# Two output channels per pointwise product, corrections as matmuls, norms by transposes

## The chip, the cores and the metric

The kernel runs on one core of a Trainium2 chip. The metric is the device time of one execution, in microseconds (us). PE is TensorE, DVE is VectorE, ACT is ScalarE, POOL is GpSimd, SP is SyncE, which issues DMAs.

## The reference

The input is 16 images of 512 channels by 64 by 64 pixels. Two layers follow each other, each added to its input. `_gn` normalizes over 32 groups of 16 channels.

```python
# layer 0: nearest dictionary row, by cosine, kept where near enough
sim = einsum('bchw,nc->bnhw', f_norm, d_norm); dist = (1 - sim) * 0.5
replace_map = (min(dist) < 0.625)
out = g * (1 - replace_map) + negative_dict[argmin(dist)] * replace_map     # g = _gn(x)
x = x + out
# layer 1: sign -> 3x3 depthwise with signs -> batchnorm -> sign -> 1x1 with signs -> batchnorm
out = conv(sign(_gn(x)), sign(w_dw), groups=C); out = batchnorm(out, 1)
out = conv(sign(out), sign(w_pw));              out = batchnorm(out, 2)
x = x + out
```

## The kernel before

An image is held in `X` (two images, four chunks `k` of 128 channels). It is cut into 8 blocks of 512 pixels, and a block into four quarters `t` of 128 pixels. The program's loop has one **step** per quarter: 32 steps an image, 17 rounds of 32. In a round, layer 0 works on image p and layer 1 on image p-1; the first round has layer 0 alone, and what follows the 16th round is layer 1 of the last image. Every engine's order is written out by hand over the steps, and semaphores join the engines. An engine works in its own order, so one instruction that waits holds all behind it.

Layer 0, in each step. PE forms similarities of 128 pixels with 512 dictionary rows in `products`: 12 matmuls of 512 columns into one of two `sim` banks. It may refill a bank only after DVE's `where` of two steps earlier. DVE takes the largest 8 (`top`), their places (`where`), and for an earlier block blends (`keep`) the gathered dictionary rows, which PE has transposed into `back` (`transpose_back`, four matmuls), and adds them to `X` (`residual`). It also takes one piece of statistics of the next image (`chunk_stats`, from a streamed copy `x_next`). In the last step of a block (t = 3) PE sums squares over channels (`norms`, with the data as the stationary operand and a column of ones), DVE copies the four columns (`take_norm`), PE spreads the earlier block's 0/1 mask over `misc` (`spread_kept`, which waits for `take_norm`), and DVE decides for the block (`choose`, four small instructions). Then POOL issues four indirect DMAs (`gather`) for the rows that were chosen. ACT makes the normalized values, their f16 high part and squares; POOL makes the f16 low part (`low`) and adds the squares (`add_squares`).

Layer 1 has 16 units an image (`u` of 4 row bands, chunk `k` of 4), each with the upper and the lower half image packed in one number: BASE * upper + lower. `UNITS` gives a unit every even step. PE does 9 matmuls of 512 columns (`depthwise`) into one of two `dwp` banks. One step later DVE rounds the lower half off (`round_lower`) and subtracts it in the bank (`take_lower_off`); ACT takes two signs a step later (`mids`). When four units of a band are there, `PRODUCTS` gives eight pointwise products, two in every odd step: four matmuls each into one of two `pwp` banks (m % 2), for one half and 128 output channels. One step later DVE multiplies and adds the result to `X` (`finish`), and POOL has added the batchnorm bias to `X` before (`add_bias`). SP stores what is finished, loads the image after next in its place, and streams `x_next`, in one queue.

```python
STEPS = NB * NT            # 32 steps an image
UNITS = by_step((unit_step(q, i), (q, i)) for q in range(NI) for i in range(CS))
```

## Time and profile before

| | us |
|---|---|
| median of three executions | 2742.99 (2741.64 to 2746.07) |
| profiled execution, its own time | 2744.24 |
| profiled execution, its span from first to last instruction | 2742.4 |
| busy in the span: PE / DVE / POOL / ACT | 2656.1 / 2472.9 / 2194.0 / 2101.0 |
| granted TensorE clock, mean | 0.999 |

Busy times are unions of the instructions' spans. Two DVE instructions in a row overlap by a little under 0.1 us, and matmuls of 512 columns are drawn 0.38 us long though the next starts after about 0.215 us, so what an instruction takes of its engine is read from start to start.

### The profile page before, as it was taken

What the parts mean: (1) busy time and instruction counts of PE and PEld (TensorE: products, weight loads), DVE (VectorE), ACT (ScalarE), POOL (GpSimd) and SP (SyncE); (2) the same over time, 40 slices, a digit from 0 to 9 for tenths busy, and PEclk for the clock granted to TensorE, in tenths of its full rate; (3) what the DMA queues carried; (4) which work ended last, traced back from release to release, by engine and by line L of the source; (5) the groups of instructions that cost most, each with busy time, mean ns of one, the idle gap of its engine ahead of it and who ended that gap; (6) DMA issues with size and microseconds to landing.
All of it is one profiled execution on the core that took longest, in us unless ns stands there. A gap on an engine that the chain in (4) does not pass through costs nothing.

```text
span 2742.4 us, 45760 instructions
## 1 busy us (share of the span) xinstructions
PE 2656.1 (97%) x14192; PEld 1412.1 (51%) x14192; DVE 2472.9 (90%) x5575; ACT 2101.0 (77%) x3270; POOL 2194.0 (80%) x2189
## 2 busy tenths in 40 slices
PE   3989999999999999999999999999999999999989
PEld 1445555555555555555555555555555555555543
DVE  6998999899999999999989999999999989988877
ACT  5777787787878778787777778788787777878765
POOL 2878888788888888888888888887888888888865
PEclk9999999999999999999999999999999999999999
DMA  8344566556656555665665655665665665644334
GB/s 299 97 132 132 202 205 205 198 192 213 214 188 212 200 203 198 221 204 185 215 208 191 227 197 196 205 215 185 215 214 186 210 209 196 206 161 149 122 117 154
DMA packets 244676, 526.29 MB, mean 192 GB/s; under 512 B 22209, under 2 KB 22209, under 8 KB 244418
## 3 DMA queue, kind: packets, MB, share of 16 engines
q1 hardware_dynamic: 201792, 389.07, 39.8%
q0 software_dynamic: 40960, 134.25, 16.5%
q8 instruction: 116, 1.90, 0.3%
q14 instruction: 126, 1.03, 0.1%
q10 hardware_dynamic: 1682, 0.04, 0.0%
HBM read 389.06 MB, written 135.27 MB: 191 GB/s over the span
## 4 chain that ended last, share of the span: by engine, by line
PE 84%; DVE 6%; issue 3%; POOL 3%; DMA 2%; ACT 2%; SPq 0%; ACTq 0%; DVEq 0%; POOLq 0%
PE dwp L945 16%; PE pwp L957 15%; PE sim L901 14%; PE sim L903 14%; PE sim L902 14%; PE back L925 7%; PE misc L887 3%; DMA x_next<-in_x 2%; POOL rows L427 1%; DVE bn L648 1%; PE misc L914 1%; DVE X L773 1%; DVE X L751 1%; POOL g_lo L394 1%; DVE back L743 1%
## 5 line engine op out<-in xcount | busy, mean ns | idle before, releaser
L901 PE MATMUL sim<-dT_hi,g_hi 128*128 128x512 f16 x2048 | 776.1, 379 | 18.5 <-POOL g_lo L394 13.3
L903 PE MATMUL sim<-dT_hi,g_lo 128*128 128x512 f16 x2048 | 776.6, 379 | 0.0
L902 PE MATMUL sim<-dT_lo,g_hi 128*128 128x512 f16 x2048 | 776.5, 379 | 0.0
L516 ACT ACTIVATE sq_ring<-X,aff_q 128x512 f32<-128x512 f32 x512 | 411.9, 805 | 455.0 <-POOL sq_sum L387 455.0
L394 POOL TENSOR_TENSOR g_lo<-g_ring,g_hi 128x512 f16<-128x512 f32 x512 | 594.6, 1161 | 203.8 <-ACT g_hi L511 201.2
L427 POOL DMA_INDIRECT rows<-table,row_at x512 | 494.0, 965 | 254.3 <-DVE row_at L735 119.2
L945 PE MATMUL dwp<-plane,diag 128*128 128x512 bf16 x2304 | 547.3, 382 | 7.7 <-POOL plane L417 6.3
L716 DVE MAX8 tops<-sim 128x8 f32<-128x512 f32 x512 | 354.9, 693 | 149.4 <-PE sim L903 148.8
L957 PE MATMUL pwp<-mid,pw 128*128 128x512 fp8e4 x2048 | 483.8, 379 | 0.4 <-ACT mid L553 0.4
L503 ACT ACTIVATE g_ring<-X,aff_g 128x512 f32<-128x512 f32 x512 | 411.5, 804 | 79.0 <-POOL g_lo L394 77.3
L523 ACT ACTIVATE g_sel<-X,aff 128x512 f32<-128x512 f32 x512 | 411.1, 803 | 20.4 <-DVE back L743 20.0
L743 DVE COPY_PREDICATED back<-misc,g_sel 128x512 f32<-128x512 int32 x512 | 350.9, 685 | 15.7 <-PE back L925 7.0
L773 DVE SCALAR_TENSOR_TENSOR X<-pwp,bn_i,X 128x512 f32<-128x512 f32 x512 | 358.9, 739 | 6.5 <-PE pwp L957 4.2
L721 DVE FIND_INDEX8 top_at<-tops,sim 128x8 uint32<-128x512 f32 x512 | 353.3, 690 | 0.0
L945 PEld LDWEIGHTS dwp<-plane,diag 128*128 128x128 fp8e4 x2304 | 223.5, 97 | 234.8 <-POOL plane L417 7.8
L751 DVE SCALAR_TENSOR_TENSOR X<-back,X 128x512 f32<-128x512 f32 x512 | 343.8, 672 | 0.2
L901 PEld LDWEIGHTS sim<-dT_hi,g_hi 128*128 128x128 f16 x2048 | 213.1, 104 | 246.0 <-issue 21.6
L541 ACT ACTIVATE halves<-X,neg_mean 128x512 bf16<-128x512 f32 (+5 forms) x512 | 338.4, 709 | 0.0
L417 POOL TENSOR_TENSOR plane<-halves 128x512 bf16<-128x512 bf16 (+2 forms) x256 | 296.8, 1159 | 47.8 <-ACT halves L541 37.5
L648 DVE BATCH_NORM_STATS2 bn<-x_next 128x6 f32<-128x512 f32 x448 | 308.3, 688 | 23.8 <-DMA x_next<-in_x 23.2
L387 POOL TENSOR_TENSOR sq_sum<-sq_sum,sq_ring 128x512 f32<-128x512 f32 x256 | 325.4, 1271 | 1.1 <-ACT sq_ring L516 0.9
L903 PEld LDWEIGHTS sim<-dT_hi,g_lo 128*128 128x128 f16 x2048 | 200.0, 98 | 242.6 <-issue 1.0
(92 smaller groups left out, 3354.3 us busy)
## 6 DMA issues: line engine op xcount, KB each, us to landing
x_next<-in_x SPq DMA_DIRECT2D x448, 256.0 KB, 5.8
X<-in_x SPq DMA_DIRECT2D x96, 1024.0 KB, 6.8
out<-X SPq DMA_DIRECT2D x96, 1024.0 KB, 6.1
X<-in_x SPq DMA_DIRECT2D x64, 512.0 KB, 5.8
out<-X SPq DMA_DIRECT2D x64, 512.0 KB, 3.5
rows<-table,row_at POOLq DMA_INDIRECT x512, 5.6
rows<-in_L_conv_negative_dict SPq DMA_DIRECT2D x1, 1024.0 KB, 6.0
X<-in_L_conv_w_pw SPq DMA_DIRECT2D x1, 1024.0 KB, 8.9
```

Source lines behind the costliest of these rows:

```text
L394: pool.tensor_tensor(g_lo[:, g % 2, k], g_ring[:, k % 2], g_hi[:, g % 2, k], ALU.subtract).then_inc(lo_ok, 1)
L427: pool.indirect_dma_start(rows[:, g % 2, t, :], None, table[:, :], bass.IndirectOffsetOnAxis(row_at[:, g % 2, t:t + 1], 0)).then_inc(gathe ...
L503: a.activation(g_ring[:, k % 2], X[:, slot(g), k, px(b)], ACT.Identity, bias=aff_g[:, slot(g), 1, k:k + 1], scale=aff_g[:, slot(g), 0, k:k ...
L516: a.activation(sq_ring[:, k % 2], X[:, slot(g), k, block_px(g)], ACT.Square, bias=aff_q[:, slot(g), 1, k:k + 1], scale=aff_q[:, slot(g), 0 ...
L523: a.activation(g_sel[:, k % 2], X[:, slot(g), k, block_px(g)], ACT.Identity, bias=aff[:, slot(g), 1, k:k + 1], scale=aff[:, slot(g), 0, k: ...
L743: v.copy_predicated(back[:], misc[:].bitcast(I32), g_sel[:, k % 2]).then_inc(sel_ok, 1)
L773: v.scalar_tensor_tensor(xv, pwp[m % 2][:], bn_i[:, 1, n:n + 1], xv, ALU.mult, ALU.add).then_inc(out_ok, 1)
L901: t_.matmul(sim[t % 2][:], g_h, dT_hi[:, k], start=(k == 0), stop=False)
L902: t_.matmul(sim[t % 2][:], g_h, dT_lo[:, k], start=False, stop=False)
L903: last = t_.matmul(sim[t % 2][:], g_l, dT_hi[:, k], start=False, stop=(k == KC - 1))
L945: last = t_.matmul(dwp[i % 2][:], diag[:, k, tap], plane[:, k, dy:dy + ROWS, dx:dx + W], start=(tap == 0), stop=(tap == 8))
L957: last = t_.matmul(pwp[m % 2][:], pw[:, k, n * P:(n + 1) * P], mid[:, u % 2, k, m // KC], start=(k == 0), stop=(k == KC - 1))
```

## The change

In layer 1, `pw` now holds two weights in one f16 number: the sign for output chunk 2j plus 1/1024 of the sign for chunk 2j+1. One product of four matmuls gives both channels, so an image has 16 pairs `(q, u, m)` (4 bands, m of 4: half m // 2, slot j = m % 2) where it had 32 products. `SPLITS`: DVE rounds the sum to its whole part `whole` (f16, in SBUF) one step after the product (`split_pair`), and PE subtracts `whole` in the bank with one matmul against minus the identity (`take_whole_off`). `SECOND_ADDS`: DVE adds the rest, times 1024, from the bank to `X` (`add_second`), another step later. `FIRST_ADDS`: DVE adds `whole` to `X` (`add_first`), with both of its inputs in SBUF. The subtraction of the lower half in `dwp` becomes one matmul of PE as well, and `lower` is fp8. `round_at` is the constant of the rounding, with a correction that a few set-up instructions work out (`rounding_points`).

In layer 0, `norms` are four transposes into the whole of `misc`, which DVE sums (`reduce_sum` instead of a copy of four columns); `choose` has three small instructions instead of four, and the zero row stands at the end of the table. Stores are placed two steps later, and so are the loads behind them. Small set-up tiles share the memory of `sq_sum`.

```diff
@@ -62,6 +62,7 @@
+PACK = 1024.0
@@ -84,10 +85,16 @@
 def product_step(q, u, m):
 
     if q < NI - 2 or (q < NI - 1 and u < NU - 1):
-        return STEPS * (q + 1) + 9 + 2 * KC * (u + 1) + m // 2 * 2
+        return STEPS * (q + 1) + 9 + 2 * KC * (u + 1) + 2 * m
     if q < NI - 1:
-        return STEPS * NI + 8 + m // 4
-    return STEPS * NI + 9 + KC * (u + 1) + m // 2
+        return STEPS * NI + 8 + m
+    return STEPS * NI + 9 + KC * (u + 1) + m
+
+
+def first_add_step(q, u, m):
+
+    step = product_step(q, u, m)
+    return step + (3 if step < STEPS * NI + 8 and m % 2 == 0 else 1)
+PAIRS = [(q, u, m) for q in range(NI) for u in range(NU) for m in range(KC)]
+PRODUCTS = by_step((product_step(*pair), pair) for pair in PAIRS)
+SPLITS = by_step((product_step(*pair) + 1, pair) for pair in PAIRS)
+FIRST_ADDS = by_step((first_add_step(*pair), pair) for pair in PAIRS)
+SECOND_ADDS = by_step((product_step(*pair) + 2, pair) for pair in PAIRS)
...
-        lower = sb("lower", [P, 2, BP], BF16)
+        lower = sb("lower", [P, 2, BP], FP8)
+        whole = sb("whole", [P, 2, BP], FP16)
-        pw = sb("pw", [P, KC, C], FP8)
+        pw = sb("pw", [P, KC, 2, P], FP16)
-        ones = sb("ones", [P, 1], FP32)
+        minus16 = sb("minus16", [P, P], FP16)
...
-                sp.wait_ge(out_ok, 2 + q * (2 * CS) + (2 * KC * (b % NU) + KC * (b // NU) + (i + 1) * n))
+                done = q * CS + KC * (b % NU) + 2 * (b // NU) + (i + 1) * n // 2
+                sp.wait_ge(first_ok, done)
+                sp.wait_ge(second_ok, done)
...
-            ready = [(product_step(q, b % NU, KC * (b // NU) + (i + 1) * (KC // PARTS[b]) - 1) + 1, (q, b, i))
+            ready = [(product_step(q, b % NU, 2 * (b // NU) + (i + 1) * 2 // PARTS[b] - 1) + 3, (q, b, i))
...
+            v.tensor_scalar(bn_packed[:], bn_i[:, 1, :], PACK, None, ALU.mult)
+            v.scalar_tensor_tensor(pw[:].rearrange("p k j c -> p (k j) c"), sign_pairs[:, :, 1], 1.0 / PACK,
+                                   sign_pairs[:, :, 0], ALU.mult, ALU.add)
+            v.tensor_tensor(sign_products, sign_pairs[:, :, 1], sign_pairs[:, :, 0],
+                            ALU.mult).then_inc(overlap_in, 1)
+
+            def rounding_points():
+
+                dve.wait_ge(overlap_mm, 1)
+                then(v.tensor_scalar(overlap, pwp[0][:, 0:2], 0.5, None, ALU.mult))
+                then(v.tensor_scalar(nearest, overlap, ROUND, ROUND, ALU.add, ALU.subtract))
+                then(v.tensor_tensor(odd_half, overlap, nearest, ALU.subtract))
+                then(v.scalar_tensor_tensor(odd, odd_half, 4.0, odd_half, ALU.mult, ALU.mult))
+                v.tensor_scalar(round_at[:], odd, ROUND, None, ALU.add).then_inc(weights_ok, 1)
...
-                v.tensor_copy(n2[:, g % 2], misc[:, 0:NT]).then_inc(norm_used, 1)
+                v.reduce_sum(n2[:, g % 2], misc[:].rearrange("p (t c) -> p t c", t=NT), AX.X).then_inc(norm_used, 1)
...
-                dve.wait_ge(pick, 4 * g + 1)
-                v.scalar_tensor_tensor(taken[:], q_min[:], Q_FACTOR, n2[:, s], ALU.mult,
-                                       ALU.is_lt).then_inc(pick, 1)
-                dve.wait_ge(pick, 4 * g + 2)
-                v.tensor_scalar(kept[:, s], taken[:], -1.0, 1.0, ALU.mult, ALU.add).then_inc(pick, 1)
-                v.scalar_tensor_tensor(row_at[:, s], top_at[:, s, :, 0], 1.0, taken[:], ALU.add,
-                                       ALU.mult).then_inc(pick, 1)
+                dve.wait_ge(pick, 3 * g + 1)
+                v.scalar_tensor_tensor(kept[:, s], q_min[:], Q_FACTOR, n2[:, s], ALU.mult,
+                                       ALU.is_ge).then_inc(pick, 1)
+                dve.wait_ge(pick, 3 * g + 2)
+                v.scalar_tensor_tensor(row_at[:, s], kept[:, s], float(ND), top_at[:, s, :, 0], ALU.mult,
+                                       ALU.max).then_inc(pick, 1)
...
-                v.tensor_scalar(lower[:, i % 2], dwp[i % 2][:], ROUND, ROUND, ALU.add,
-                                ALU.subtract).then_inc(lower_ok, 1)
-
-            def take_lower_off(q, i):
-
-                dve.wait_ge(lower_ok, q * CS + i + 1)
-                v.tensor_tensor(dwp[i % 2][:], dwp[i % 2][:], lower[:, i % 2],
-                                ALU.subtract).then_inc(upper_ok, 1)
-
-            def finish(q, u, m):
-
-                n = m % KC
-                dve.wait_ge(pw_ok, 2 * CS * q + 2 * KC * u + m + 1)
-                dve.wait_ge(bias_ok, q * CS + KC * u + n + 1)
-                xv = X[:, q % 2, n, px(u + m // KC * NU)]
-                v.scalar_tensor_tensor(xv, pwp[m % 2][:], bn_i[:, 1, n:n + 1], xv, ALU.mult,
-                                       ALU.add).then_inc(out_ok, 1)
+                v.tensor_scalar(lower[:, i % 2], dwp[i % 2][:], ROUND, ROUND, ALU.add, ALU.subtract,
+                                saturate=False).then_inc(lower_ok, 1)
+
+            def split_pair(q, u, m):
+
+                n, j = q * CS + KC * u + m, m % 2
+                dve.wait_ge(pw_ok, n + 1)
+                at_least(dve, first_ok, n - 1)
+                at_least(dve, rest_ok, n - 1)
+                v.tensor_scalar(whole[:, j], pwp[j][:], round_at[:, j:j + 1], round_at[:, j:j + 1], ALU.add,
+                                ALU.subtract).then_inc(whole_ok, 1)
+
+            def add_first(q, u, m):
+
+                n, k = q * CS + KC * u + m, 2 * (m % 2)
+                dve.wait_ge(whole_ok, n + 1)
+                dve.wait_ge(bias_ok, q * CS + KC * u + k + 1)
+                xv = X[:, q % 2, k, px(u + m // 2 * NU)]
+                v.scalar_tensor_tensor(xv, whole[:, m % 2], bn_i[:, 1, k:k + 1], xv, ALU.mult,
+                                       ALU.add).then_inc(first_ok, 1)
+
+            def add_second(q, u, m):
+
+                n, k = q * CS + KC * u + m, 2 * (m % 2) + 1
+                dve.wait_ge(rest_ok, n + 1)
+                dve.wait_ge(bias_ok, q * CS + KC * u + k + 1)
+                xv = X[:, q % 2, k, px(u + m // 2 * NU)]
+                v.scalar_tensor_tensor(xv, pwp[m % 2][:], bn_packed[:, k:k + 1], xv, ALU.mult,
+                                       ALU.add).then_inc(second_ok, 1)
...
-                for q, u, m in PRODUCTS.get(step - 1, []):
-                    finish(q, u, m)
-                for q, i in UNITS.get(step - 1, []):
-                    take_lower_off(q, i)
+                for q, u, m in SPLITS.get(step, []):
+                    split_pair(q, u, m)
+                for q, u, m in SECOND_ADDS.get(step, []):
+                    add_second(q, u, m)
...
+                for q, u, m in FIRST_ADDS.get(step, [])[:1]:
+                    add_first(q, u, m)
                 if returned(step):
                     residual(*returned(step))
+                for q, u, m in FIRST_ADDS.get(step, [])[1:]:
+                    add_first(q, u, m)
...
-                    last = t_.matmul(misc[:, t:t + 1], sq_sum[:, g % 2, t * P:(t + 1) * P], ones[:],
-                                     start=True, stop=True)
+                    last = t_.transpose(misc[:, t * P:(t + 1) * P], sq_sum[:, g % 2, t * P:(t + 1) * P],
+                                        ident[:])
...
+            def take_lower_off(q, i):
+                pe.wait_ge(lower_ok, q * CS + i + 1)
+                t_.matmul(dwp[i % 2][:], minus16[:], lower[:, i % 2], start=False, stop=True,
+                          skip_group_check=True).then_inc(upper_ok, 1)
             def pointwise(q, u, m):
 
-                n = m % KC
+                n, j = q * CS + KC * u + m, m % 2
                 if m == 0:
                     pe.wait_ge(mid_ok, 2 * (q * CS + KC * (u + 1)))
-                pe.wait_ge(out_ok, 2 * CS * q + 2 * KC * u + m + 1)
+                at_least(pe, second_ok, n - 1)
                 for k in range(KC):
-                    last = t_.matmul(pwp[m % 2][:], pw[:, k, n * P:(n + 1) * P],
-                                     mid[:, u % 2, k, m // KC], start=(k == 0), stop=(k == KC - 1))
+                    last = t_.matmul(pwp[j][:], pw[:, k, j], mid[:, u % 2, k, m // 2], start=(k == 0),
+                                     stop=(k == KC - 1))
                 last.then_inc(pw_ok, 1)
 
+            def take_whole_off(q, u, m):
+                pe.wait_ge(whole_ok, q * CS + KC * u + m + 1)
+                t_.matmul(pwp[m % 2][:], minus16[:], whole[:, m % 2], start=False, stop=True,
+                          skip_group_check=True).then_inc(rest_ok, 1)
...
+            pe.wait_ge(overlap_in, 1)
+            for j in range(2):
+                for k in range(KC):
+                    last = t_.matmul(pwp[0][:, j:j + 1], sign_products[:, 2 * k + j], ones16[:], start=(k == 0),
+                                     stop=(k == KC - 1))
+            last.then_inc(overlap_mm, 1)
...
+                for q, i in UNITS.get(step - 1, []):
+                    take_lower_off(q, i)
+                for q, u, m in SPLITS.get(step, []):
+                    take_whole_off(q, u, m)
```

How the order moves, on DVE. Before, from the end of t = 3 (its `residual`, L751) through t = 0 to the start of t = 1, in a round with layer 1:

```order
L751 SCALAR_TENSOR_TENSOR X,x_sums<-back,X 128x512
L729 SCALAR_TENSOR_TENSOR q_min<-tops 128x4
L731 SCALAR_TENSOR_TENSOR taken<-q_min,n 128x4
L734 TENSOR_SCALAR kept<-taken 128x4
L735 SCALAR_TENSOR_TENSOR row_at<-top_at,taken 128x4
L648 BN_STATS bn<-x_next 128x6
L773 SCALAR_TENSOR_TENSOR X<-pwp,bn_i,X 128x512 x2
L716 MAX tops<-sim 128x8
L743 COPY_PREDICATED back<-misc,g_sel 128x512
L721 MAX_INDEX top_at<-tops,sim 128x8
L751 SCALAR_TENSOR_TENSOR X,x_sums<-back,X 128x512
L648 BN_STATS bn<-x_next 128x6
```

The same place after the change (L808 is `split_pair`, L817 `add_first`, L792 `residual`):

```order
L776 SCALAR_TENSOR_TENSOR row_at<-kept,top_at 128x4
L690 BN_STATS bn<-x_next 128x6
L808 TENSOR_SCALAR whole<-pwp,round_at 128x512
L758 MAX tops<-sim 128x8
L784 COPY_PREDICATED back<-misc,g_sel 128x512
L763 MAX_INDEX top_at<-tops,sim 128x8
L817 SCALAR_TENSOR_TENSOR X<-whole,bn_i,X 128x512
L792 SCALAR_TENSOR_TENSOR X,x_sums<-back,X 128x512
L817 SCALAR_TENSOR_TENSOR X<-whole,bn_i,X 128x512
L690 BN_STATS bn<-x_next 128x6
```

Two adds from `pwp` ahead of `top` become one split ahead of it, and both first adds of the block stand at t = 0, on either side of `residual`.

DVE in t = 3 after the change, which before had `round_lower` and `take_lower_off`, a copy of 128x4 and then the same (L799 is `round_lower`, L826 `add_second`, L753 `take_norm`):

```order
L799 TENSOR_SCALAR lower<-dwp 128x512
L826 SCALAR_TENSOR_TENSOR X<-pwp,bn_packed,X 128x512
L753 TENSOR_REDUCE n<-misc 128x4
L758 MAX tops<-sim 128x8
L784 COPY_PREDICATED back<-misc,g_sel 128x512
L763 MAX_INDEX top_at<-tops,sim 128x8
L792 SCALAR_TENSOR_TENSOR X,x_sums<-back,X 128x512
L771 SCALAR_TENSOR_TENSOR q_min<-tops 128x4
L773 SCALAR_TENSOR_TENSOR kept<-q_min,n 128x4
L776 SCALAR_TENSOR_TENSOR row_at<-kept,top_at 128x4
```

A large sum stands ahead of `top` where a small copy stood.

On PE, the end of a step t = 3 before (L957 is `pointwise`, L914 `spread_kept`, L925 `transpose_back`):

```order
L901 MATMUL sim<-dT_hi,g_hi 128x512
L902 MATMUL sim<-dT_lo,g_hi 128x512
L903 MATMUL sim<-dT_hi,g_lo 128x512
L914 MATMUL misc<-ident,kept 128x128 x4
L925 MATMUL back<-ident,rows 128x128 x4
L957 MATMUL pwp<-mid,pw 128x512 x8
```

and after (L1020 is `pointwise`, L1010 the new `take_lower_off`):

```order
L959 MATMUL sim<-dT_hi,g_hi 128x512
L960 MATMUL sim<-dT_lo,g_hi 128x512
L961 MATMUL sim<-dT_hi,g_lo 128x512
L972 MATMUL misc<-ident,kept 128x128 x4
L983 MATMUL back<-ident,rows 128x128 x4
L1020 MATMUL pwp<-mid,pw 128x512 x4
L1010 MATMUL dwp<-lower,minus 128x512
```

Eight matmuls of 512 columns become five. In even steps the nine of `depthwise` are followed by one more, `take_whole_off`.

## Rows read from the trace of the kernel before

**Rows 1.** Busy time, share of the span and instructions of each engine, from the page.
```profile
PE 2656.1 (97%) x14192; PEld 1412.1 (51%) x14192; DVE 2472.9 (90%) x5575; ACT 2101.0 (77%) x3270; POOL 2194.0 (80%) x2189
```

**Rows 2.** Stretches by round: length, busy time (instructions), then PE clock, DMA.
```profile
56.70:172.60 115.90, 105.40 (x583) 56.37 (x581) 106.39 (x263) 84.87 (x127) 94.80 (x86) 1.00 0.32 96
172.60:326.20 153.60, 147.00 (x794) 78.80 (x793) 138.49 (x324) 121.89 (x189) 128.40 (x124) 0.99 0.46 151
326.20:2314.00 1987.80, 1978.08 (x10633) 1058.79 (x10631) 1839.77 (x4165) 1557.83 (x2414) 1641.89 (x1633) 1.00 0.60 204
2314.00:2478.00 164.00, 164.00 (x884) 87.92 (x882) 144.69 (x333) 129.03 (x201) 136.54 (x136) 1.00 0.53 180
2478.00:2637.70 159.70, 159.54 (x856) 84.94 (x855) 132.72 (x287) 120.38 (x186) 128.87 (x130) 1.00 0.41 139
2637.70:2742.40 104.70, 91.75 (x423) 39.98 (x420) 75.54 (x123) 59.44 (x92) 53.66 (x66) 0.98 0.38 141
```

**Rows 3.** DVE by line in 326.2 to 2314 us: busy, mean ns, idle before.
```profile
L716 DVE MAX8 tops<-sim 128x8 f32<-128x512 f32 x384 | 266.2, 693 | 94.0 <-PE sim L903 93.6
L648 DVE BATCH_NORM_STATS2 bn<-x_next 128x6 f32<-128x512 f32 x384 | 264.3, 688 | 23.8 <-DMA x_next<-in_x 23.2
L711 DVE COPY n<-misc 128x4 f32<-128x4 f32 x96 | 14.9, 156 | 0.0
```

**Rows 4.** PE in order of time, one step t = 3: start, length.
```profile
1001.83 0.38 PE L901 MATMUL sim<-dT_hi,g_hi 128*128 128x512 f16 x1
...
1003.12 0.95 PE L887 MATMUL misc<-ones,sq_sum 128*128 128x1 f32 x8
1003.93 0.38 PE L901 MATMUL sim<-dT_hi,g_hi 128*128 128x512 f16 x1
...
1005.45 0.60 PE L925 MATMUL back<-ident,rows 128*128 128x128 f32 x4
1005.89 1.89 PE L957 MATMUL pwp<-mid,pw 128*128 128x512 fp8e4 x8
1007.62 0.38 PE L901 MATMUL sim<-dT_hi,g_hi 128*128 128x512 f16 x1
```

**Rows 5.** DVE in order of time, two instructions of layer 1.
```profile
1002.71 0.68 DVE L758 TENSOR_SCALAR lower<-dwp 128x512 bf16<-128x512 f32 x1
1003.42 0.70 DVE L764 TENSOR_TENSOR dwp<-dwp,lower 128x512 f32<-128x512 f32 x1
```

**Rows 6.** DVE in order of time, from `choose` through a step t = 0.
```profile
1008.75 0.15 DVE L735 SCALAR_TENSOR_TENSOR row_at<-top_at,taken 128x4 uint32<-128x4 uint32 x1
...
1009.42 1.39 DVE L773 SCALAR_TENSOR_TENSOR X<-pwp,bn_i,X 128x512 f32<-128x512 f32 x2
1010.73 0.69 DVE L716 MAX8 tops<-sim 128x8 f32<-128x512 f32 x1
...
1013.20 0.69 DVE L648 BATCH_NORM_STATS2 bn<-x_next 128x6 f32<-128x512 f32 x1
1013.80 0.67 DVE L758 TENSOR_SCALAR lower<-dwp 128x512 bf16<-128x512 f32 x1
```

**Rows 7.** POOL in order of time, the same stretch.
```profile
1009.17 1.02 POOL L427 DMA_INDIRECT rows<-table,row_at  x1 [0.75 <-DVE row_at L735]
...
1013.00 0.95 POOL L427 DMA_INDIRECT rows<-table,row_at  x1 [0.30 <-issue]
1013.97 1.17 POOL L394 TENSOR_TENSOR g_lo<-g_ring,g_hi 128x512 f16<-128x512 f32 x1
```

**Rows 8.** DVE in order of time, a `choose` of another block.
```profile
1028.92 1.13 DVE L731 SCALAR_TENSOR_TENSOR taken<-q_min,n 128x4 f32<-128x4 f32 x1
1030.09 0.17 DVE L734 TENSOR_SCALAR kept<-taken 128x4 bf16<-128x4 f32 x1
```

**Rows 9.** POOL in order of time, the same stretch.
```profile
1028.74 1.30 POOL L417 TENSOR_TENSOR plane<-halves 128x576 bf16<-128x576 bf16 x1 [2.07 <-ACT halves L541]
```

**Rows 10.** One line of DVE over the span: length in ns, min/median/max.
```profile
L731 DVE SCALAR_TENSOR_TENSOR taken<-q_min,n x128: 161/164/1203, 67.1 to 2640.6; 128x4 f32<-128x4 f32 x128
```

**Rows 11.** Who waited for whom, the whole span: us in total, times, longest.
```profile
POOL g_lo L394 <- ACT g_hi L511: 201.2, 243, 45.1
POOL rows L427 <- DVE row_at L735: 119.2, 116, 8.0
POOL rows L427 <- issue: 105.8, 348, 0.3
PE misc L914 <- DVE n L711: 8.4, 10, 1.1
```

96 lines of the change are left out of this document (54 added, 42 removed).

## The prediction

> **What bounds the kernel now.** I read the totals first: PE is busy 97% of the span, DVE 90%, POOL 80%, ACT 77% [rows 1]. A share does not say who waits for whom, so next come the rounds [rows 2]. Twelve rounds, from 326.2 to 2314 us, are alike: 384 `top`s lie in them, 32 to a round [rows 3], so a round lasts 1987.8 / 12 = 165.65 us. In it PE is busy 164.8, DVE 153.3, POOL 136.8. DVE's largest idle time there, 94 us or 7.8 a round, ends with PE's similarities [rows 3]. PE has the round, and DVE is the next bound, only 12 us behind. In the first stretch (layer 0 alone, 115.9 us) the two are about even, 105.4 and 106.4, and in the last two full ones DVE has less statistics to take: 144.7 and 132.7 against 164.0 and 159.5 on PE [rows 2].
>
> **What PE gets.** From start to start, six matmuls of 512 columns take 1003.12 - 1001.83 = 1.29 us, 0.215 each; eight pointwise ones take 1.73 us, four transposes 0.44, and one `norms` 0.81 [rows 4]. Per round:
> - 128 pointwise matmuls become 64: -13.8 us.
> - 16 corrections in `dwp` and 16 in `pwp`, one matmul of 512 columns each: +6.9 us.
> - `norms`, 8 times: four transposes of the same kind as in `transpose_back`, 0.44 for 0.81: -3.0 us.
>
> No f16 weight against an fp8 stream stands in the trace; f16 and fp8 weights both run at 0.215 [rows 4], and I take that. Sum -9.9: PE needs 154.9 us a round.
>
> **What DVE gets.** Start to start, an add from PSUM takes (1010.73 - 1009.42) / 2 = 0.655, and `chunk_stats` 0.60 [rows 6]. `round_lower` takes 0.71 because the subtraction behind it waits for it, and the subtraction takes 0.61 by its form, as any 512-element read of PSUM [rows 5]. Per round:
> - 32 `finish`: -21.0; 16 subtractions: -9.8; 16 `round_lower` no longer waited for at once: -1.7.
> - 16 splits, with a scalar per partition as in the adds, 0.65: +10.4; 16 second adds: +10.5.
> - 16 first adds: +10.5, if nothing holds them.
> - `take_norm`, 8 times: it copied 4 columns in 0.16 [rows 3], and now sums 512 from PSUM. Bounds: nothing added below, a whole 512-element read above, 0.61 for some 0.07 that the copy held. It reads 512 elements, so I take the upper end: +4.4.
> - `choose` has one small instruction less but one more wait inside: -0.2.
>
> Sum +3.1: DVE needs 156.4 us a round. The kernel therefore changes its bound: PE 154.9, DVE 156.4. The round cannot follow PE down to 154.9.
>
> **What two engines that close cost each other.** Today PE idles 0.8 us a round since DVE has time to spare. With both full, each wait is paid. I walked one block of four steps by these rows. DVE is 1.9 us into step t = 3 when `take_norm` ends (0.60 + 0.655 + 0.61). PE's `spread_kept` waits for that, and its transposes follow, 0.66 together; DVE does `top` (0.61) meanwhile and then waits for them about 0.2 to 0.3 us. This wait exists before, 8.4 us in the span [rows 11], where DVE came early. I put 0.25 on each of 8 blocks: 2.0 a round. PE's new waits for DVE cost nothing: `take_whole_off` stands last in PE's step and needs a split that DVE makes at the start of its step; if it were late, the next similarities would be. `take_lower_off` likewise has a whole step, and the ACT sign that waits for it follows one step later.
>
> **The first adds against POOL.** This is the disputed price. A DVE instruction with two inputs in SBUF stands in the trace only in small form. `taken<-q_min,n` takes 164 ns as a rule and up to 1203 [rows 10]. In one such case it starts at 1028.92, while POOL's `pack` runs from 1028.74 to 1030.04, and ends at 1030.05 [rows 8, 9]: it sat out POOL's whole instruction. The adds and `keep` have one input in PSUM, and never did this. The first adds are the first large instructions with both inputs in SBUF. The Trainium skill (SBUF — State Buffer, "SBUF: two separate sides") says the pair of ports that DVE and GpSimd share is an exclusive lock, taken by a DVE instruction with two SBUF inputs against a GpSimd one that reads SBUF, and that the loser waits for the whole instruction; on `taken` the trace agrees with 1.13 us for 0.16; read to hold for gathers too it would give the 2790 of the second rival, read for POOL's arithmetic alone the sum here. Where do they land? Both stand at t = 0, when POOL issues gathers. After `row_at` the gathers run from 0.27 to 5.05 us [rows 6, 7]. By the durations above the first of them starts at 3.0 and the second at 4.3 us, 0.75 us before POOL's `low` comes. No row shows whether a gather holds the ports. If it doesn't, the first is free, and the second is caught when a wait has pushed DVE by over 0.75 us; I take one block in four at about 1.1 us (`low` is 1.17 long), 0.25 a block, 2.0 a round. Below it is nothing, above it both are caught in every block, 2.3 a block.
>
> So a round is 156.4 + 2.0 + 2.0 = 160.4 us, 5.2 less than now. POOL has 136.8 busy and some 6.6 between gathers (105.8 us in 16 rounds [rows 11]); 16 instructions pushed back by 0.65 add 10.4, in all 154, below the round.
>
> **The sum,** against the profiled execution's own 2744.24 us (1.3 above the median):
> - twelve like rounds: -62.
> - 2314 to 2478: DVE 144.7 + 3.1 is below PE's 154.1: -8. 2478 to 2637.7: PE sets it: -9.
> - 172.6 to 326.2, PE 147 and DVE 138.5, some of layer 1: -5.
> - first stretch: DVE +4.4, PE -3, the two were even: +2.5.
> - set-up: two DVE instructions of 1024 elements between the scales and the first statistics, on DVE's path, about 1.1 each by twice the 512-element reads, 0.7 at least, and a small one: +2.4. `rounding_points` lies under PE's first products, +1.1 at most.
> - the end, layer 1 alone: a unit on PE is nine matmuls, eight products (3.66 us), then nine, four and two (3.23), 16 times -6.9; the last pixels go through split, matmul and add, +1.3: -5.
>
> In all -84: 2660 profiled, 2659 beside the median. SP's stores come two steps later in its queue. Behind a store that waits there stands the next `x_next`, for which DVE already waits 23.2 us [rows 3]; I leave that as it is, and at worst it gives 2 us a round.
>
> **Rivals.**
> - *DVE alone sets the round, nothing added* (156.4): 4 us a round more, on twelve rounds and part of two, about 2608. For it: the second add has its margin. Against it: PE and DVE within 1% of each other, joined by two banks.
> - *The second first add is always caught behind `low`.* One mechanism: DVE reaches it after 5.05 us. It needs only 0.75 us of delay at t = 0, which a wait for `keep`'s inputs could give each time. Price 1.16 for the 0.25 assumed, on about 104 blocks: +95, 2754, slower. It decides from 0.8 us a block (84 / 104) over my figure. If gathers hold the ports as well, the first is caught too (0.95 of each 1.25 us is a gather [rows 7], 0.36 on average) and pushes the second into `low`: about 2790.
> - *Something between*: gathers catch only the part in progress, 0.36 twice a block: +75, about 2735. Or POOL, at 154 plus its waits for `high` (201 us in the span, 12 a round [rows 11]), paces the round at 164 to 166: 2710 to 2745.
> - *The exchange brings nothing*: if f16 weights with an fp8 stream took twice 0.215, pointwise would take back 13.8 us and the round 168; each row of mixed types speaks against it.
>
> **Numbers.** Forecast case, 2625 to 2700: 0.60. DVE alone, below 2625: 0.08. Between, 2700 to 2737: 0.12; within 0.2% (5.5 us, what a measurement tells from no change), 2737 to 2749: 0.05. Slower: 0.15. Faster is 0.80. The range 2620 to 2750 leaves out part of the second case and most of the slower one.
>
> **What would show it.** PE in a like round about 155 us busy and no longer full; DVE over 155 and idle under 3 for PE's similarities; start to start 0.44 us for `norms` and 0.215 for every matmul. The first adds' lengths tell the dispute: about 0.7 us for both, or a second one that runs to 1.8 and ends with POOL's `low`; gathers longer than 0.95 where a first add lies over them. The prediction fails if the first adds are long in most blocks, if `take_norm` makes PE wait over 0.5 us a block, or if POOL has no idle time left.

## The result and the profile after

The changed kernel takes 2869.72 us (median of four executions, 2865.77 to 2877.44) against 2743.89 for the kernel before (four, 2741.64 to 2746.07) on the same chip. The ratio is 1.0462, interval 1.0437 to 1.0487. It is slower, where I had forecast 2660. In what follows, "round" is one of the twelve like rounds unless another is named.

The totals of the kernel after, from the page: busy time, share of the span and instructions of each engine, against [rows 1].

```profile
PE 2568.9 (90%) x13176; PEld 1297.7 (45%) x13176; DVE 2681.4 (94%) x5454; ACT 2104.1 (73%) x3270; POOL 2221.8 (78%) x2190
```

DVE has fewer instructions than before (5454 for 5575) and is busy 208 us longer. The stretches of the kernel after, by round, cut where those of [rows 2] are: length, busy time (instructions) of PE, PEld, DVE, ACT and POOL, then PE clock, DMA share and GB/s.

```profile
58.10:173.60 115.50, 103.13 (x551) 52.63 (x549) 108.46 (x255) 84.85 (x127) 94.32 (x86) 1.00 0.32 96
173.60:325.90 152.30, 140.56 (x747) 72.95 (x746) 137.63 (x309) 120.04 (x187) 127.91 (x122) 1.00 0.48 153
325.90:2419.60 2093.70, 1915.95 (x9866) 971.54 (x9866) 2022.89 (x4069) 1560.98 (x2413) 1665.32 (x1632) 0.98 0.60 193
2419.60:2588.40 168.80, 159.36 (x821) 81.51 (x821) 157.77 (x325) 129.36 (x201) 137.19 (x136) 0.97 0.54 175
2588.40:2746.30 157.90, 152.18 (x798) 78.17 (x796) 134.60 (x281) 121.61 (x188) 130.96 (x131) 1.00 0.45 141
2746.30:2865.60 119.30, 86.62 (x368) 35.26 (x365) 81.65 (x128) 59.76 (x93) 55.26 (x66) 0.91 0.34 124
```

A round is now 2093.7 / 12 = 174.5 us where it was 165.65, and 160.4 was forecast. The twelve of them are 105.9 us longer, of 123.2 in the whole span; the end behind the last `top` is another 14.6 (119.3 for 104.7), and the rest is 2.7. PE is busy 159.7 a round: its work went down, and it is no longer full. DVE is busy 168.6 a round where 156.4 was worked out. So DVE is the bound, as forecast, but 12 us fuller than its work. Its lines in the twelve rounds, against [rows 3]: busy, mean ns, idle before them.

```profile
L817 DVE SCALAR_TENSOR_TENSOR X<-whole,bn_i,X 128x512 f32<-128x512 f16 x192 | 305.4, 1591 | 0.0
L758 DVE MAX8 tops<-sim 128x8 f32<-128x512 f32 x384 | 264.7, 689 | 18.6 <-PE sim L961 18.1
...
L690 DVE BATCH_NORM_STATS2 bn<-x_next 128x6 f32<-128x512 f32 x384 | 263.3, 686 | 8.0 <-DMA x_next<-in_x 8.0
...
L826 DVE SCALAR_TENSOR_TENSOR X<-pwp,bn_packed,X 128x512 f32<-128x512 f32 x192 | 142.0, 739 | 0.0
```

DVE's idle time for PE's similarities is down from 94 us to 18.6, 1.6 a round, as it should be where DVE is the bound. L817, the first add, is drawn 1591 ns on average; L826, the second add, has the same size and form with an input in PSUM instead, and takes 739. The reader should look at such a pair first: same work, twice the time, so something holds it. The lengths of the first adds over the span (min/median/max in ns):

```profile
L817 DVE SCALAR_TENSOR_TENSOR X<-whole,bn_i,X x256: 730/744/8385, 266.4 to 2860.8; 128x512 f32<-128x512 f16 x128
```

The median is short. Each block of the second layer has two first adds. Of the 128 that stand ahead of `residual`, 126 take under 0.8 us. Of the 128 behind it, 44 take 2.4 us and 13 take 8.4, one in each of thirteen rounds; two in the last image take 1.0 and 1.5, and the other 69 are short. Over 0.74 each, the 57 held ones lose 173.1 us, 3.04 each. One of the 2.4 us kind, DVE in order of time:

```profile
1004.56 0.73 DVE L817 SCALAR_TENSOR_TENSOR X<-whole,bn_i,X 128x512 f32<-128x512 f16 x1
...
1005.82 2.42 DVE L817 SCALAR_TENSOR_TENSOR X<-whole,bn_i,X 128x512 f32<-128x512 f16 x1
```

and POOL in the same stretch:

```profile
1004.30 0.95 POOL L454 DMA_INDIRECT rows<-table,row_at  x1 [0.30 <-issue]
1005.55 0.95 POOL L454 DMA_INDIRECT rows<-table,row_at  x1 [0.30 <-issue]
1006.52 1.16 POOL L421 TENSOR_TENSOR g_lo<-g_ring,g_hi 128x512 f16<-128x512 f32 x1
1007.62 0.77 POOL L440 COPY plane<-plane 128x132 bf16<-128x132 bf16 x1
```

The first add of the pair runs through a gather (1004.30 to 1005.25) in 0.73 us: a running gather does not hold it. The second is drawn from 1005.82, 0.27 us into the last gather and 0.70 before `low` (L421). It comes to its end 0.56 us after `low` does, most of its own 0.74, so only then did most of it run. It was held before `low` ran, and all through it. POOL's small copy stands right behind `low` and is stretched too, from 0.29 us as a rule to 0.77: there DVE had the turn first.

The place of an add decides sharply. 58 second adds begin under the last gather of their block. The 57 that begin 0.26 to 0.29 us into it are held. This one begins 0.25 us into it, 0.72 ahead of `low`, and is not; first DVE, then POOL:

```profile
2010.50 0.75 DVE L817 SCALAR_TENSOR_TENSOR X<-whole,bn_i,X 128x512 f32<-128x512 f16 x1
```

```profile
2010.25 0.95 POOL L454 DMA_INDIRECT rows<-table,row_at  x1 [0.30 <-issue]
2011.22 1.16 POOL L421 TENSOR_TENSOR g_lo<-g_ring,g_hi 128x512 f16<-128x512 f32 x1
```

One of the long kind, DVE first:

```profile
1090.42 8.37 DVE L817 SCALAR_TENSOR_TENSOR X<-whole,bn_i,X 128x512 f32<-128x512 f16 x1
```

and POOL beside it:

```profile
1090.14 0.95 POOL L454 DMA_INDIRECT rows<-table,row_at  x1 [0.30 <-issue]
1091.10 1.17 POOL L421 TENSOR_TENSOR g_lo<-g_ring,g_hi 128x512 f16<-128x512 f32 x1
1092.21 1.28 POOL L444 TENSOR_TENSOR plane<-halves 128x576 bf16<-128x576 bf16 x1
1093.44 1.26 POOL L414 TENSOR_TENSOR sq_sum<-sq_sum,sq_ring 128x512 f32<-128x512 f32 x1
1094.66 1.15 POOL L421 TENSOR_TENSOR g_lo<-g_ring,g_hi 128x512 f16<-128x512 f32 x1
1095.79 1.22 POOL L430 TENSOR_SCALAR X<-X,bn_b 128x1152 f32<-128x1152 f32 x1
1096.99 1.25 POOL L414 TENSOR_TENSOR sq_sum<-sq_ring 128x512 f32<-128x512 f32 x1
```

Six POOL instructions follow each other without a gap, and DVE gets no turn between any two of them. It finishes at 1098.79, 0.55 behind the sixth.

Such a hold costs on PE too. The stretch from 1095.5 to 1105.6 us, which begins during it, with the columns of the stretches above, and three rows of PE in it:

```profile
1095.50:1105.60 10.10, 5.55 (x14) 2.05 (x15) 8.93 (x12) 5.94 (x10) 4.97 (x5) 0.50 0.67 222
```

```profile
1100.05 0.61 PE L1010 MATMUL dwp<-lower,minus 128*128 128x512 fp8e4 x1 [7.90 <-DVE lower L799]
1100.45 0.63 PE L959 MATMUL sim<-dT_hi,g_hi 128*128 128x512 f16 x1
1100.87 0.63 PE L960 MATMUL sim<-dT_lo,g_hi 128*128 128x512 f16 x1
```

PE stands 7.90 us for the held DVE, and the granted clock falls to 0.50, the lower of its two levels; matmuls of 512 columns then start 0.43 us apart instead of 0.215. In the twelve rounds this happens twelve times, each time during one of the long holds, and lasts 89 us in all. In the kernel before it does not happen in these rounds.

The largest wait of PE in the kernel after, over the span (us in total, times, longest):

```profile
PE dwp L1010 <- DVE lower L799: 145.1, 58, 7.9
```

PE's new idle time comes mostly before L1010, `take_lower_off`, which I had given "a whole step": with DVE held for up to 7.6 us it is not enough.

### The profile page after: what moved, and what is told of

Its sections match the earlier page's. It is cut to its first block, busy times and chain, and to the rows that moved or that the text cites. A ratio compares the mean times of both kernels' runs of the same rounds, so it can differ in the third digit from the quotient of the medians.

```text
span 2865.6 us, 44023 instructions
## 1 busy us (share of the span) xinstructions
PE 2568.9 (90%) x13176; PEld 1297.7 (45%) x13176; DVE 2681.4 (94%) x5454; ACT 2104.1 (73%) x3270; POOL 2221.8 (78%) x2190
## 4 chain that ended last, share of the span: by engine, by line
DVE 39%; PE 34%; issue 16%; POOL 6%; ACT 4%; DMA 1%; DVEq 0%; ACTq 0%; SPq 0%; POOLq 0%
PE dwp L1003 8%; DVE X L792 6%; PE sim L959 5%; PE sim L960 5%; PE sim L961 5%; DVE bn L690 5%; DVE X L817 5%; DVE back L784 5%; DVE tops L758 4%; PE back L983 3%; PE pwp L1020 3%; DVE X L826 3%; DVE lower L799 3%; POOL rows L454 2%; DVE whole L808 2%
## 5 line engine op out<-in xcount | busy, mean ns | idle before, releaser
L959 PE MATMUL sim<-dT_hi,g_hi 128*128 128x512 f16 x2048 | 786.1, 384 | 24.0 <-POOL g_lo L421 18.4
L421 POOL TENSOR_TENSOR g_lo<-g_ring,g_hi 128x512 f16<-128x512 f32 x512 | 594.1, 1160 | 267.2 <-ACT g_hi L540 264.7
L960 PE MATMUL sim<-dT_lo,g_hi 128*128 128x512 f16 x2048 | 785.4, 383 | 0.0
L454 POOL DMA_INDIRECT rows<-table,row_at x512 | 500.7, 978 | 287.2 <-DVE row_at L776 164.3
L817 DVE SCALAR_TENSOR_TENSOR X<-whole,bn_i,X 128x512 f32<-128x512 f16 x256 | 364.3, 1423 | 0.0
L792 DVE SCALAR_TENSOR_TENSOR X<-back,X 128x512 f32<-128x512 f32 x512 | 344.8, 673 | 0.2
L1003 PEld LDWEIGHTS dwp<-plane,diag 128*128 128x128 fp8e4 x2304 | 219.6, 97 | 254.4 <-issue 18.6
L983 PE MATMUL back<-ident,rows 128*128 128x128 f32 x2048 | 312.8, 275 | 14.9 <-DVE X L792 6.9
L959 PEld LDWEIGHTS sim<-dT_hi,g_hi 128*128 128x128 f16 x2048 | 204.4, 100 | 253.2 <-issue 44.5
L540 ACT ACTIVATE g_hi<-g_ring 128x512 f16<-128x512 f32 x512 | 315.7, 617 | 0.4
```

The lines of the kernel that those rows point to most:

```text
L421: pool.tensor_tensor(g_lo[:, g % 2, k], g_ring[:, k % 2], g_hi[:, g % 2, k], ALU.subtract).then_inc(lo_ok, 1)
L454: pool.indirect_dma_start(rows[:, g % 2, t, :], None, table[:, :], bass.IndirectOffsetOnAxis(row_at[:, g % 2, t:t + 1], 0)).then_inc(gathe ...
L792: v.scalar_tensor_tensor(xv, back[:], 1.0, xv, ALU.mult, ALU.add, accum_out=x_sums[:, k, g % NB:g % NB + 1]).then_inc(x1_ok, 1)
L817: v.scalar_tensor_tensor(xv, whole[:, m % 2], bn_i[:, 1, k:k + 1], xv, ALU.mult, ALU.add).then_inc(first_ok, 1)
L959: t_.matmul(sim[t % 2][:], g_h, dT_hi[:, k], start=(k == 0), stop=False)
L960: t_.matmul(sim[t % 2][:], g_h, dT_lo[:, k], start=False, stop=False)
```

## The experiments

**The first adds.** Theory A: `low`, next in POOL's order behind the last gather, holds the second first add of a pair. Three kernels take the meeting away in three ways: the add earlier, its operand out of SBUF, POOL later.

Both first adds ahead of the residual:

```diff
-                for q, u, m in FIRST_ADDS.get(step, [])[:1]:
+                for q, u, m in FIRST_ADDS.get(step, []):
                     add_first(q, u, m)
...
                     residual(*returned(step))
-                for q, u, m in FIRST_ADDS.get(step, [])[1:]:
-                    add_first(q, u, m)
```

> Both first adds ahead of the residual, so the second starts about 3.7 us after row_at instead of 4.35, before the low of POOL is next in its queue. Theory A (a first add is shut out by an SBUF instruction of POOL that stands queued behind the last gather; 57 adds held, 174 us in all): the holds vanish, both adds 0.73 to 0.75 us, round 160 to 162, time 2670 to 2700. Theory B (a gather that is running holds the add): the second add lies under the last gather here too and stays held, time 2820 to 2870. Theory C (the holds are not what sets the time, the hand-overs between PE and DVE are): adds short, time still over 2800.

Measured: 2795.76 us (2791.63 to 2800.31), kernel before 2741.62 beside it, ratio 1.0193 (1.0173 to 1.0213).

The first adds read the bank `misc` in PSUM where they read `whole` in SBUF; everything else stays, so the sums of layer 1 hold other numbers:

```diff
-                v.scalar_tensor_tensor(xv, whole[:, m % 2], bn_i[:, 1, k:k + 1], xv, ALU.mult,
+                v.scalar_tensor_tensor(xv, misc[:], bn_i[:, 1, k:k + 1], xv, ALU.mult,
```

> The first adds read the mask bank in PSUM instead of the whole part in SBUF, so the sums of layer 1 are other numbers; length, place and waits are as in the changed kernel. Theories A and B: no add is held, all 0.74 us, time 2670 to 2700. Theory C: adds short, time over 2800.

Measured: 2782.26 (2780.86 to 2785.66), ratio 1.0145 (1.0129 to 1.0162).

POOL waits with `low` of a step t = 0 until the step's first adds are done:

```diff
+                    added = sum(len(v) for at, v in FIRST_ADDS.items() if at <= step)
+                    if t == 0 and step < STEPS * NI:
+                        at_least(pool, first_ok, added)
                     low(g + 1, t)
```

> POOL waits for the first adds of the step before the low of t = 0; the order of DVE is that of the changed kernel. Theory A: the low is not in line behind the gather, the second add takes 0.75 us though the last gather runs beneath it, POOL loses 0.1 to 0.3 us a block, time 2670 to 2710. Theory B: the add waits for the gather to end at least, 1.2 to 1.5 us each, time 2700 to 2760. Theory C: over 2800.

Measured: 2791.49 (2788.55 to 2794.57), ratio 1.0183 (1.0166 to 1.02).

All three end nearly all of the holds. The first adds with both ahead of the residual, over the span (min/median/max in ns):

```profile
L817 DVE SCALAR_TENSOR_TENSOR X<-whole,bn_i,X x256: 724/739/1297, 266.8 to 2792.5; 128x512 f32<-128x512 f16 x128
```

The longest is 1297 ns, and 751 from PSUM and 1619 with POOL waiting, where it was 8385. Adds of more than 0.8 us lose 1.3, 0 and 1.1 us in total over 0.74 each, where they lost 175.2. With POOL waiting, the same meeting can be seen without `low`. DVE in order of time:

```profile
1001.90 0.74 DVE L820 SCALAR_TENSOR_TENSOR X<-whole,bn_i,X 128x512 f32<-128x512 f16 x1
```

and POOL in that stretch:

```profile
1001.63 0.95 POOL L454 DMA_INDIRECT rows<-table,row_at  x1 [0.30 <-issue]
1002.72 1.15 POOL L421 TENSOR_TENSOR g_lo<-g_ring,g_hi 128x512 f16<-128x512 f32 x1
```

The add starts 0.27 us after the last gather began, as in the held case (1005.55 and 1005.82), and takes 0.74 instead of 2.42. All 58 second adds that begin 0.25 to 0.29 us into the last gather of this kernel are short. The gather is the same; what differs is that `low` was not free to go. So it is the SBUF instruction next in line that shuts DVE out, and not the gather. Theory A holds for the holds, but the kernels win back only 74 to 87 us of the 2870, and were expected near 2685. All three forecasts of the time missed, by 81 to 96 us: a second cause of similar size remains.

The gathers are not free of DVE either. Their lengths (min/median/max in ns) with both adds ahead of the residual, then with the adds from PSUM:

```profile
L454 POOL DMA_INDIRECT rows<-table,row_at x512: 942/951/1500, 70.0 to 2688.4; - x171
L454 POOL DMA_INDIRECT rows<-table,row_at x512: 942/947/1177, 70.5 to 2675.0; - x171
```

In the first of the two, 104 gathers take 1.15 to 1.50 us, each with a first add over a part of it, and they cost POOL 34 us. In the kernel after there are 22, and with the adds from PSUM none (its 1177 ns is a gather at 70.5 us, ahead of layer 1). So an add from SBUF goes through a running gather unharmed, and at some places the gather waits for the add.

**Norms alone.** The kernel before, with this edit only:

```diff
-                v.tensor_copy(n2[:, g % 2], misc[:, 0:NT]).then_inc(norm_used, 1)
+                v.reduce_sum(n2[:, g % 2], misc[:].rearrange("p (t c) -> p t c", t=NT), AX.X).then_inc(norm_used, 1)
...
-                    last = t_.matmul(misc[:, t:t + 1], sq_sum[:, g % 2, t * P:(t + 1) * P], ones[:],
-                                     start=True, stop=True)
+                    last = t_.transpose(misc[:, t * P:(t + 1) * P], sq_sum[:, g % 2, t * P:(t + 1) * P],
+                                        ident[:])
```

> The kernel before with the norms alone changed: four transposes and a sum over 512 elements. By the prediction's rows PE has 3.0 us a round less and stays the bound, DVE 4.4 more: -0.37 us x 128 blocks = -47, time 2695 to 2705, if the sum hides on DVE. Rival: the spread of the mask waits for the longer sum, about 0.2 to 0.4 us a block, and eats it: 2725 to 2745.

Measured: 2737.03 (2727.93 to 2740.16, ten executions), ratio 0.9982 (0.9972 to 0.9992). Where PE is the bound, 3.0 us less on it should give 47 us over the kernel, and gives 5. Its waits over 330 to 2330 us:

```profile
PE misc L914 <- DVE n L711: 28.3, 35, 2.0
```

PE's wait for `n` was 8.4 in the whole span [rows 11]. PE reaches `spread_kept` sooner and DVE's piece is longer, so about 20 of the 36 us that twelve rounds should give become a wait. Where the rest goes these rows do not show.

**The second cause.** The waits of statistics, over the span, with both first adds ahead of the residual (us, times, longest):

```profile
DVE bn L690 <- DMA x_next<-in_x: 86.2, 25, 5.5
```

It is 85.3 with the adds from PSUM and 82.7 with POOL waiting, 25 times each, 23.2 before [rows 3] and only 8.0 in the kernel after. This is Theory D, and the term that I had left at "at worst 2 us a round": it takes over when the holds go. SP's queue and DVE where it happens, in the first of the three kernels; SP in order of time:

```profile
1065.38 0.40 SPq L354 DMA_DIRECT2D out<-X  x1
1065.82 0.47 SPq L338 DMA_DIRECT2D X<-in_x  x1
1066.34 1.88 SPq L344 DMA_DIRECT2D x_next<-in_x  x2
```

DVE in order of time:

```profile
1075.78 0.69 DVE L690 BATCH_NORM_STATS2 bn<-x_next 128x6 f32<-128x512 f32 x1 [4.83 <-DMA x_next<-in_x]
```

A store waits at the head of the queue for an add of its own step; behind it stand a load of `X` and two pieces of `x_next`, which go out together. The statistics that wait for such a piece start 9.4 us after that issue, and DVE has stood 4.83 us of them. With both first adds early, SP's order alone is changed:

```diff
             for step in range(TOTAL):
+                for p, n in STATS.get(step + 1, []):
+                    if p > 1:
+                        stream(p, n)
                 for q, b, i in stores.get(step, []):
...
-                for p, n in STATS.get(step + 1, []):
-                    if p > 1:
-                        stream(p, n)
```

> The kernel with both first adds ahead of the residual (2796 us), and in SP's queue the streamed copy of a step stands ahead of the stores and loads of that step. Theory D (in the last band a store waits in SP's queue for a first add of its own step and holds the next x_next behind it; DVE then stands 4.5 us at step 13 and 2.3 us at step 17 of each round): the two waits go, 6.8 us x 13 rounds, time 2705 to 2730. Rival E (the transfers themselves collide, so order in the queue does not matter): 2780 to 2800.

Measured: 2726.01 (2725.65 to 2728.24), kernel before 2740.02 beside it, ratio 0.9945 (0.9924 to 0.9966): 70 us less. The same row of this kernel:

```profile
DVE bn L690 <- DMA x_next<-in_x: 5.7, 8, 1.8
```

81 us of waiting went, and 70 us of time. With the waits the falls of the clock went as well: nine in the twelve rounds before this edit, each 3.4 or 6.8 us long, and none after it. The kernel before with that order alone (the same diff) is the cross-check:

> The kernel before, with the streamed copies ahead of stores and loads in SP's queue. DVE waits 23 us for them there, about 2 a round, and PE sets the round: no change, within 5 us of the kernel before. If DVE's waits reach PE: up to 20 us faster.

Measured: 2733.34 (2731.02 to 2733.72), ratio 0.9964 (0.995 to 0.9977). There it is worth 9 us. So most of the price of the order belongs to the change; that it is the stores two steps later, and not a DVE that is now the bound, was not tested apart.

**The norms in the changed kernel.** First the old norms (ones column and copy) in the kernel with streams first:

```diff
-                v.reduce_sum(n2[:, g % 2], misc[:].rearrange("p (t c) -> p t c", t=NT), AX.X).then_inc(norm_used, 1)
+                v.tensor_copy(n2[:, g % 2], misc[:, 0:NT]).then_inc(norm_used, 1)
...
-                    last = t_.transpose(misc[:, t * P:(t + 1) * P], sq_sum[:, g % 2, t * P:(t + 1) * P],
-                                        ident[:])
+                    last = t_.matmul(misc[:, t:t + 1], sq_sum[:, g % 2, t * P:(t + 1) * P], ones[:],
+                                     start=True, stop=True)
```

> The kernel of the run before with the norms as they were, a column of ones and a copy of four columns. If DVE sets the round, it has 8 x 0.53 = 4.3 us less of it and PE 3.0 more (157.9): 2.5 to 4 us a round less than the run before, 30 to 60 us faster than it. If PE's own waits set it, no faster or up to 20 us slower.

Measured: 2712.01 (2709.47 to 2713.07), ratio 0.9888 (0.9867 to 0.9909): 14 us less than with transposes. In this place the norms by transposes are a loss, half of what I expected or less: with the old ones PE is busy 1969.93 of 2000 us and takes over at 162.3 a round, for 163.5. Then the transposes again, but made and taken at the end of the step t = 2:

```diff
                 if g < BLOCKS:
-                    if t == NT - 1:
-                        take_norm(g)
                     top(g, t)
...
                     chunk_stats(p_n, n)
+                if g < BLOCKS and t == NT - 2:
+                    take_norm(g)
...
-                    if t == NT - 1:
-                        norms(g)
                     products(g, t, range(KC // 2, KC))
...
+                if g < BLOCKS and t == NT - 2:
+                    norms(g)
```

> As the run with streams first, and PE makes the norms at the end of step t = 2 and DVE sums them at the end of t = 2, so the spread of the mask no longer waits for a sum that DVE makes just ahead of top. If the wait of top to keep and of PE's spread (3.1 + 1.5 us of DVE a round) comes from that order: 3 to 4.5 us a round less, time 2650 to 2690. If DVE's own work sets the round whatever the order: within 10 us of the run with streams first.

Measured: 2700.66 (2699.89 to 2701.2), ratio 0.985 (0.983 to 0.987): 25 us less than with streams first alone, 11 above the range that I had given. PE's wait at `spread_kept` in 330 to 2330 us, with streams first:

```profile
PE misc L970 <- DVE n L753: 36.6, 64, 2.4
```

and with the norms a step earlier too:

```profile
PE misc L970 <- DVE n L753: 1.3, 3, 0.8
```

The wait is gone. The same move in the kernel before with norms by transposes:

> The kernel before with the norms alone changed, as the run that gave 2737, but made and summed at the end of step t = 2. The term of the prediction was -47 for this part. If PE's wait for the sum ate it (92 us of waits in 2000): 2695 to 2710. If DVE at 158 beside PE at 162 eats it whatever the order: 2725 to 2740.

Measured: 2715.61 (2715.45 to 2720.83), kernel before 2743.55 beside it, ratio 0.9899 (0.9882 to 0.9915). The transposes alone gave 5 us, and moved they give 28: still short of 47. By the rows of before DVE then needs 153.3 + 4.4 = 157.7 a round and PE 161.8, close together, so I read the rest as their waits for each other. A part of it stands in the waits of 330 to 2330 us:

```profile
PE misc L887 <- DVE back L743: 15.2, 13, 2.9
```

`norms` (L887) write `misc`, and a step earlier they must wait until `keep` (L743) has read it. The rest was not tested.

**The last image.** Behind the last `top` layer 1 runs alone, and a unit takes 4.16 us where I had 3.23. The loop, in the kernel after, first PE in order of time:

```profile
2801.95 0.38 PE L1010 MATMUL dwp<-lower,minus 128*128 128x512 fp8e4 x1
2803.29 2.12 PE L1003 MATMUL dwp<-plane,diag 128*128 128x512 bf16 x9 [0.96 <-ACT mid L582]
2805.25 1.02 PE L1020 MATMUL pwp<-mid,pw 128*128 128x512 fp8e4 x4
2806.11 0.38 PE L1010 MATMUL dwp<-lower,minus 128*128 128x512 fp8e4 x1
```

then DVE:

```profile
2801.29 0.69 DVE L799 TENSOR_SCALAR lower<-dwp 128x512 fp8e4<-128x512 f32 x1 [1.95 <-PE dwp L1003]
...
2805.45 0.69 DVE L799 TENSOR_SCALAR lower<-dwp 128x512 fp8e4<-128x512 f32 x1 [1.70 <-PE dwp L1003]
```

From one `round_lower` or depthwise to the next is 4.16 us. A unit's correction L1010 stands behind the next unit's depthwise and the pointwise product in PE's order; ACT can only then take the upper sign, and that frees the bank for the depthwise after. Two ways to shorten this. One puts the depthwise behind both:

```diff
+                last_image = step >= STEPS * NI + 8
+                if not last_image:
+                    for q, i in UNITS.get(step, []):
+                        depthwise(q, i)
...
                         take_lower_off(q, i)
+                if last_image:
+                    for q, i in UNITS.get(step, []):
+                        depthwise(q, i)
```

> As the run with the norms a step earlier (2701 us), and for the last image alone PE makes the subtraction of the lower half ahead of the next depthwise instead of behind it. Theory F (at the end a unit goes round nine matmuls, four, the subtraction, ACT's sign and back to the bank, 4.16 us where PE has 3.23 of work): 0.7 to 0.9 us a unit less, 10 to 15 us, time 2686 to 2692. Rival: ACT or DVE sets the end, no more than 3 us.

Measured: 2735.47 (2730.8 to 2742.01, ten), ratio 0.9977 (0.9966 to 0.9987): 35 us more than without it, a miss. The end is 149 us long instead of 117: now the pointwise product, which waits for DVE's second add out of its bank, stands ahead of the depthwise, and a unit takes 5.4 us, or 7.3 where the clock falls in it. PE is busy 101.1 us there for work that was drawn 84.8 before, at a mean granted clock of 0.82 for 0.92, so a part of the 32 us is the clock and not the order. In the same kernel, the old norms in the earlier place (the diff of the old norms above, on this kernel):

> As the run before in this call, with the norms by a column of ones and a copy of four columns, both still a step earlier. DVE has 4.3 us a round less (154), PE 3.0 more (158): if DVE is the bound at 161.3 now, PE takes over at 158 to 160, 20 to 45 us faster than the run before: 2650 to 2670. If the transposes are a gain in this place, slower than it.

Measured: 2765.25 (2759.14 to 2770.85), ratio 1.0084 (1.0062 to 1.0105). I had expected 20 to 45 us less, and it is 30 more than with transposes. 7 of them lie in the end (156 for 149 us), 11 in the first two rounds, where the granted clock is 0.96 and 0.97, and 11 in the twelve. In these a round is 162.2 us with the old norms, as in the first place (162.3); with transposes it is 161.3, where it was 163.5 in the first place. So the earlier place helps the transposes and leaves the old norms as they were, and which of the two wins depends on the place. Why the clock falls in the first rounds of this kernel was not tested. The other way for the end moves only the correction to the head of PE's step:

```diff
+                last_image = step >= STEPS * NI + 8
+                if last_image:
+                    for q, i in UNITS.get(step - 1, []):
+                        take_lower_off(q, i)
                 for q, i in UNITS.get(step, []):
...
-                for q, i in UNITS.get(step - 1, []):
-                    take_lower_off(q, i)
+                if not last_image:
+                    for q, i in UNITS.get(step - 1, []):
+                        take_lower_off(q, i)
```

> As the run with the norms a step earlier (2701 us), and for the last image PE makes the subtraction of the lower half at the head of its step, ahead of the next depthwise, instead of behind it; the pointwise products stay behind the depthwise. ACT's sign then runs under the nine matmuls. If the loop PE, ACT, PE sets the end (4.16 us a unit against 3.23 of PE work): 8 to 14 us faster, 2687 to 2693. If the loop over DVE's second add sets it (5.4 us a unit in the run with the products first): within 3 us of 2701.

Measured: 2692.76 (2689.89 to 2693.91), kernel before 2742.19 beside it, ratio 0.9817 (0.9803 to 0.983). This is the best version: the change, with both first adds ahead of the residual, streams first on SP, norms a step earlier and this order in the last image. It beats the kernel before by 1.8%. Its stretches, columns as above:

```profile
330.00:2260.00 1930.00, 1889.07 (x9840) 961.10 (x9839) 1896.78 (x4057) 1549.42 (x2406) 1663.81 (x1627) 1.00 0.62 209
2260.00:2420.00 160.00, 155.96 (x816) 79.70 (x814) 151.31 (x322) 127.24 (x199) 137.71 (x135) 1.00 0.58 191
2420.00:2580.00 160.00, 153.42 (x800) 78.68 (x799) 137.97 (x287) 124.38 (x192) 135.69 (x136) 1.00 0.44 139
```

DVE is busy 1896.78 of 1930 us, 98.3%: this is now a kernel bound by DVE, as the prediction had it, with PE at 97.9% close behind.

## Why the prediction was wrong

From the kernel after to the best version the medians go 2870, 2796 (no holds), 2726 (SP's order), 2701 (norms earlier), 2693 (the last image). The forecast was 2659 on that scale.

- **The first adds against POOL: the step that failed most, 74 us.** Its question was right, and so was its timing: the last gather was to end 5.05 us behind `row_at` and the second add to stand at 4.3; it stood at 4.36. The failure is in "0.75 us before POOL's `low` comes", taken as a margin for an add of 0.74 that only a further wait could use up. No such wait was needed: 57 adds that began 0.67 to 0.71 us ahead of POOL's next instruction were held, and the one that began 0.72 ahead was not. An instruction of POOL that waits behind the running gather already keeps the add out. And the price was wrong: I took one block in four at 1.1 us, what `taken` had shown [rows 10]. 57 of 128 were held, by 3.04 us each. The Trainium skill (SBUF — State Buffer, "SBUF: two separate sides") gives the ports to the instruction that starts first, and the loser waits for the whole of it. The trace differs here: the add is drawn from 0.70 us before `low` and loses all the same, and it loses to one instruction and the wait ahead of it (2.42 us) or to six in a row (8.37). [Rows 8, 9] had one POOL instruction with a gap behind it, and could not show this. The rival that "the second first add is always caught" named the right add and a wrong condition (DVE behind 5.05 us), count (57, not about 104) and price (3.04, not 1.16), and its 2754 was far below. That gathers hold the ports against an add is refuted: 116 adds ahead of the residual lie over a gather and none takes more than 0.79 us, and the kernel with POOL waiting has the same meeting without a hold. The third rival had gathers and adds collide, with the cost on the wrong side: it is the gather that waits.
- **The clock: a cost that no term had.** The long holds let PE stand for up to 7.9 us, and the granted clock fell to its lower level for 89 us of the twelve rounds. PE was busy 42 us of these, so by an estimate from these rows half of it, 21 us or 1.8 a round, is work drawn out by the clock. DVE waited little for it (1.38 us for `sim` in the block shown). So it explains PE's busy time better than it explains the loss.
- **SP's queue: "at worst it gives 2 us a round" was wrong, 70 us.** In the three kernels without holds the statistics wait 83 to 86 us, more than five a round, and with the streams first 5.7. I had seen that the store stands ahead of the next `x_next` and put the bound without walking the queue: behind the store come a load and two streams, which share its time.
- **Why 173 us of holds gave back only 74.** The first adds are held while PE and POOL go on, and in the kernel after `x_next` is nearly always there when DVE comes for it (8.0 us of waits). When the holds go, DVE meets the queue (86 us). Two delays on DVE lay in part over each other, and each alone shows less than its own length. 173.1 - (86.2 - 8.0) is 95; the other 21 us are not accounted for.
- **The norms: the size of the coupling was right, the price on the whole was not looked at.** I put 0.25 us a block for PE's wait, 2.0 a round. Moving them away gave 25 us, 2.1 in each of the twelve rounds. But a term of PE -3.0 was booked as a gain, where DVE was about to be the bound and got 4.4 for it: the sum itself said that taking them back would be better, and in that place it was, by 14 us.
- **The end: -5 was forecast, +14.6 measured.** I summed PE's work of a unit (3.23) and did not walk the loop through DVE's `round_lower`, the correction, ACT's sign and the bank, 4.16 us. In the kernel before, the subtraction on DVE followed `round_lower` at once [rows 5]; on PE it stands behind whatever PE has in its order. Moving it gave 8 us.
- **The work of DVE: 156.4 forecast, about 158.4 measured** (busy 1963.82 of 2000 us at 161.3 a round, with the norms earlier). `split_pair` takes 0.71 from start to start and not 0.65, one us a round. The other one is spread over small instructions: `choose` takes 8.1 us a round for 7.7 before, where -0.2 was forecast, and those that stand once a round 4.4 for 2.8.
- **The stretches besides.** The round from 2419.6 is 4.8 us longer than its like, where -8 was forecast, and the one behind it 1.8 shorter, where -9 was. They did not follow PE down in the best version either: 161.7 and 158.4 us, with DVE idle 9 and 22 in the 160 us of its rows above, and PE 4 and 7. So PE's work alone does not set them. The stretch from 173.6 changed by -1.3 where -5 was forecast, the one from 58.1 by -0.4 where +2.5 was, and the set-up by +1.4 where +2.4 was.
- **What held:** the price of PE's instructions (512 columns with f16 weights against an fp8 stream 0.215 us from start to start, `norms` 0.44), that the bound moves from PE to DVE, and that a running gather leaves the first add alone. PE's busy time fell only to 159.7, not to 154.9. Of these 4.8 us the clock is 1.8, by the estimate above. In the best version the clock is 1.00 there, and PE is busy 1889.07 / 1930 x 161.3 = 157.9 a round, 3.0 over the forecast. A matmul ahead of a gap is drawn 0.17 us longer than one that is followed, and PE has more gaps; that this is the 3.0 was not tested.

What stays open: why an instruction of POOL behind a gather shuts DVE out before it starts; what ends a hold (DVE had its turn behind `low` in 44 cases though a copy stood right behind, and only after six instructions in 13); and the 34 us between the best version and the forecast. By lengths they lie in the twelve rounds (161.3 for 160.4: 11), in the two with less statistics (320.1 for 306.7: 13) and in the end (108 for 99.7: 9). The twelve are DVE at its own bound; the limit of the other two was not tested.

## What to carry to other kernels

An instruction of DVE with both inputs in SBUF should be placed where POOL's next SBUF instruction is far away or waits for something, not merely where none is running; if that can't be, give it one input in PSUM. A margin as long as the instruction itself is none. When an engine stalls, look at the granted clock behind the stall as well. When the change moves a store in a DMA queue, walk what stands behind it, and put streams that an engine at the bound needs ahead of stores and loads that it does not. When two engines end within a few per cent of each other, price each edit on both, and walk the loop through every engine at the places where one engine's correction was moved to another.

## What was unexpected of the hardware

- A first add drawn from 0.70 us before `low` was held, under a gather that alone does not hold it (0.73 and 0.74 us under gathers). The hold can last through back-to-back POOL instructions: 2.42 us behind one of 1.16, 8.37 behind six. 0.25 us into the last gather an add got through, and from 0.26 on 57 of 57 were held.
- The holds show on POOL too: a copy of 0.29 us took 0.77 when DVE's add ran at last. And a gather of 0.95 us takes up to 1.50 with an add from SBUF over it, and never with the add's input in PSUM.
- A stall of 7.9 us on PE was followed by a granted clock of 0.50 for up to 10 us, and matmuls of 512 columns 0.43 us apart for 0.215.
- Taking away 173 us of hold on the engine at the bound gave 74 us of time, and taking away 81 us of waits for a stream then gave 70.
